# Query turns ahead of the gate projection in a fused cross-attention and feed-forward kernel

## What was changed

In TensorE's loop the stage of the four query turns stands ahead of the stage of the gate projection. Nothing else differs; the same instructions run with the same semaphores.

```diff
                 t.run(project_up, -7)
                 t.run(xq_turn, -6)
+                t.run(q_turn, 0)
                 t.run(project_gate, -6)
-                t.run(q_turn, 0)
                 t.run(down, -9)
                 t.run(sum_keys, -3)
```

## What the kernel has to compute

```python
x = x + attention(ctx, layernorm(x), b, seq_len)      # 16 heads of 8, keys = ctx[..., :128]
def bitlinear(x, w): return einsum('bsi,oi->bso', act_quant(x), weight_quant(w))
def ffn(x, w_gate, w_up, w_down):                     # 128 -> 512 -> 128
    gate = silu(bitlinear(x, w_gate))
    up = bitlinear(x, w_up)
    return bitlinear(gate * up, w_down)
x = x + ffn(layernorm(x), w_gate, w_up, w_down)
```

## The kernel as it stood

| what | value |
|---|---|
| time, median of 3 runs (lowest to highest) | 189.76 us (189.6 to 189.91) |
| span of the profiled execution | 189.2 us |
| TensorE matmul busy | 145.8 us (77%) |
| VectorE busy | 145.7 us (77%) |
| ScalarE busy | 135.5 us (72%) |
| GpSimd busy | 108.2 us (57%) |
| chain that ended last, by engine | TensorE 69%, ScalarE 10%, issue 7%, VectorE 6%, DMA 4% |
| idle time of TensorE before the gate projection, for `xqT` | 11.4 us in all, 31 matmuls |

### Profiler output for the unedited kernel

The page is one execution under the profiler, slowest core; times in us unless marked ns, Lnnn a source line. Parts: engine busy times, 40 slices in busy tenths (PEclk is TensorE's granted clock), DMA queues, the critical chain, the costliest instruction groups (busy, mean ns, idle before and its releaser), DMA issues.

```text
span 189.2 us, 6135 instructions
## 1 busy us (share of the span) xinstructions
PE 145.8 (77%) x1878; PEld 92.6 (49%) x1907; DVE 145.7 (77%) x709; ACT 135.5 (72%) x235; POOL 108.2 (57%) x273
## 2 busy tenths in 40 slices
PE   0077987888888888888888888888888888674541
PEld 0043564445555555555555555555555554442231
DVE  2534056588898989899989898988888888999861
ACT  2255778888888888888888888888888887743210
POOL 5255336557676757676767676767675455555120
PEclk9999999999999999999999999999999999999555
DMA  1999950000000000000000000000000000000100
GB/s 40 300 321 325 326 192 2 5 0 3 16 17 14 17 16 17 16 19 16 14 17 14 19 14 17 16 21 14 17 14 17 16 17 17 14 16 17 31 14 28
DMA packets 12944, 9.59 MB, mean 51 GB/s; under 512 B 1008, under 2 KB 12272, under 8 KB 12912
## 3 DMA queue, kind: packets, MB, share of 16 engines
q1 hardware_dynamic: 11424, 8.39, 15.0%
q10 hardware_dynamic: 1488, 0.80, 1.5%
HBM read 7.09 MB, written 2.10 MB: 49 GB/s over the span
## 4 chain that ended last, share of the span: by engine, by line
PE 69%; ACT 10%; issue 7%; DVE 6%; DMA 4%; ACTq 1%; POOL 0%; DVEq 0%; POOLq 0%
PE scores L711 19%; PE outs L728 16%; PE turned L688 8%; PE gates L762 6%; PE turned L787 5%; PE gates L754 5%; ACT xqT L572 4%; DMA w_raw<-in_w_up 4%; PE ups L799 4%; ACT kT L538 4%; PE gates L700 3%; DVE silu_g L973 1%; ACT probs L555 1%; PE ups L800 1%; PE ups L651 1%
## 5 line engine op out<-in xcount | busy, mean ns | idle before, releaser
L555 ACT ACTIVATE probs<-scores,bias_all 128x2048 f32<-128x2048 f32 x32 | 62.8, 1963 | 0.0
L711 PE MATMUL scores<-qT,kT 32*128 32x512 f32 x256 | 38.4, 670 | 1.4 <-ACT probs L555 1.1
L728 PE MATMUL outs<-probs,v_ones 128*32 128x128 f32 x1024 | 34.6, 276 | 0.8 <-issue 0.8
L688 PE MATMUL turned<-ident_f,q_apart 128*128 128x128 f32 x128 | 21.2, 292 | 11.1 <-POOL q_apart L412 9.9
L456 POOL TENSOR_SCALAR hr<-h,h_fac 128x512 f32<-128x512 f32 x32 | 22.2, 692 | 11.5 <-issue 6.5
L438 POOL TENSOR_SCALAR xc<-x_all,neg 128x128 f32<-128x128 f32 x32 | 12.0, 376 | 29.1 <-DVE x_fac L966 27.9
L728 PEld LDWEIGHTS outs<-probs,v_ones 128*32 128x32 f32 x1024 | 26.1, 109 | 4.7 <-issue 2.0
L412 POOL TENSOR_SCALAR q_apart<-x_all,neg,rstd 128x128 f32<-128x128 f32 x32 | 14.3, 447 | 20.5 <-PE turned L688 19.8
L973 DVE SCALAR_TENSOR_TENSOR silu_g<-tanh_g,gates 128x512 f32<-128x512 f32 x32 | 21.9, 686 | 3.7 <-ACT tanh_g L581 1.9
L983 DVE SCALAR_TENSOR_TENSOR h<-ups,prod_s,silu_g 128x512 f32<-128x512 f32 x32 | 23.7, 741 | 0.0
L581 ACT ACTIVATE tanh_g<-gates,gate_s 128x512 f32<-128x512 f32 x32 | 22.1, 689 | 2.1 <-PE gates L762 2.1
(11 more groups left out here) (89 smaller groups left out, 293.1 us busy)
## 6 DMA issues: line engine op xcount, KB each, us to landing
ctx_all<-in_ctx SPq DMA_DIRECT2D x1, 2048.0 KB, 15.2
result<-x_all SPq DMA_DIRECT2D x32, 64.0 KB, 1.5
ctx_all<-in_ctx SPq DMA_DIRECT2D x1, 1024.0 KB, 11.7
ctx_all<-in_ctx SPq DMA_DIRECT2D x2, 256.0 KB, 7.0
ctx_all<-in_ctx SPq DMA_DIRECT2D x1, 512.0 KB, 9.5
x_all<-in_x SPq DMA_DIRECT2D x1, 512.0 KB, 9.2
x_all<-in_x SPq DMA_DIRECT2D x2, 128.0 KB, 5.8
w_raw<-in_w_gate ACTq DMA_DIRECT2D x1, 256.0 KB, 6.8
```

The lines of the kernel that those rows point to most:

```text
L555: act.activation(probs[:, p, :, :].rearrange("p h q -> p (h q)"), scores[:, :], ACT.Exp, bias=bias_all[:, t.at(k)], scale=SCALE).then_inc( ...
L688: last = pe.transpose(turned[:, 128 * j:128 * (j + 1)], q_apart[:, p, 128 * j:128 * (j + 1)], ident_f[:, :])
L711: last = pe.matmul(scores[:, 512 * g:512 * (g + 1)], kT[rows, p, :], qT[rows, p, :], start=True, stop=True)
L728: last = pe.matmul(sums_ps[32 * c:32 * (c + 1), 128 * r:128 * (r + 1)], pair[:, 32 * i:32 * (i + 1)], probs[:, p, 2 * (4 * r + c) + i, :], ...
```

## Expected

TensorE's chain of 4.76 us a turn was the limit, then the silu and key turn circle at about 4.61; 25 to 26 turns times 0.15 is 3.8 us, 189.8 less 3.8 gives 186.0 us, between 184.6 and 187.9.

## Timing with the edit

The kernel now needs 0.84% less time.

With the query turns ahead of the gate projection the kernel took 187.68 us (median of 20 runs) where the kernel before took 189.57 us in runs beside it: ratio 0.9916, interval 0.9889 to 0.9943, so about 1.6 us (1.1 to 2.1). The ratio is taken over runs in the chip's faster state and is not the quotient of the two medians. It is faster, by less than half of the 3.8 us forecast. A second comparison, in which the kernel before took 191.1 us, gave 0.9883, interval 0.9828 to 0.9939.

A forecast was written before the change was run, and what follows sets the result against it.

The forecast's parts named there:

- The hole at the gate: TensorE stands still 0.29 us a turn while ScalarE copies the turned tokens; query turns placed ahead of the gate fill it.
- the 0.35 us that the forecast gave for TensorE alone: TensorE's own work per steady turn was to shrink by about 0.35 us, not all of which could be cashed.
- Another circle: Two other loops of waits, over exponential and scores and over silu and key turn, were to cap the gain at 0.15 us.
- The circle that the forecast named: Exponential, tanh, silu, key turn, copies: 0.20 us of room, about 0.15 after a handover, so a turn falls to about 4.61.
- the room over the scores: Between the exponential's end (101.47) and the scores' start (101.71): 0.24 us, 0.20 after a handover of 0.04.
- The count: Turns holding both a gate and query turns: 26, of which 25 to 26 gain 0.15 us each, 3.8 us in all.
- The feared wake-up loss: TensorE, asleep before the key turn, wakes 0.15 us late each turn; time stays about 189.7 us; within 0.2% given 0.06.

## Looking back

### Why the forecast had the mechanism and not the size

**The hole at the gate was real, and the change closes it: right.** Before, TensorE stood still in each steady turn while ScalarE copied the turned tokens. After, the query turns fill that time: TensorE's idle time ahead of the gate fell from 11.4 to 2.2 us over the whole span, and the copy is out of the chain of waits. With half of the exponential and the attention scaling left out of both kernels, the same change took a turn from 4.76 to 4.40 us, 0.36 us, which is the whole hole and the 0.35 us that the forecast gave for TensorE alone.

**Another circle (a closed loop of waits between engines) stops the gain: right. Which one and how soon: wrong.** This is the main cause of the outcome. In the full kernel a turn fell from 4.76 to 4.67 us only, because the exponential then closes it: the exponential must end before the next scores start, and the next exponential starts behind a copy that comes five TensorE stages after those scores. Leaving out the attention scaling on VectorE left the turn at 4.67 us and put this circle into the chain of waits. Leaving out half of the exponential brought it to 4.60. The circle that the forecast named, over silu and the key turn, was about 0.02 us from closing: silu's end to the key turn's load was 0.09 us in the kernel after, against 0.07 where that load did wait for silu (in a kernel with the key turn moved ahead of the turns of the quantised product).

**The step that failed is the room over the scores.** The forecast read 0.24 us between the exponential's end and the scores' load in the kernel before, took off 0.04 us for the handover, and so kept 0.20 us; it named silu and the key turn as the tighter circle, with 0.15. The only 0.04 in the rows that it cited belongs to another pair, the copy of the tokens and the gate. Behind the exponential the handover measured 0.11 us in the kernel after (end 99.34, load 99.45) and 0.12 us with the scaling left out, where TensorE had nothing else in hand. The trace of the kernel before had this size too: over all its turns the gap from the exponential to the scores' load is never below 0.11 us (39.77 to 39.88 in an early turn, where TensorE stood waiting), and from silu to the key turn's load never below 0.07. The scores also end 1.17 us after their load when they start from a wait (99.45 to 100.62), against 1.14 us when they follow the sums without one. So 0.24 less 0.11 less 0.03 is 0.10 us of room, and 0.09 was gained; silu's 0.20 less 0.07 is 0.13, so the order of the two circles was wrong and not only their sizes. The Trainium skill, Perfetto Trace Analysis, in its section on DVE and Act engine instructions, says that the profiler's end of an instruction lies ahead of the moment at which its semaphore is visible to other engines. The traces agree, with 0.04 to 0.12 us from the end to the start it releases; they show too that the gap depends on the pair and on where it stands: with the exponential split in two, the score matmuls that waited in the middle of their stage began 0.04 us behind the second half. None of these runs settles why the whole exponential's gap is the longest.

**A circle the forecast did not price at all.** The down projection writes the PSUM bank that VectorE's h product reads, so it waits for that product. In the kernel after, the product ends at 97.93 us and the down weights' load begins at 98.00. Its limit is 4.60 us a turn, shown by halving the exponential. In the full kernel the exponential's circle is longer, so this one cost nothing there: leaving out the attention scaling, which brings the product forward, left the turn at 4.67 us, as did moving the product one place earlier; moving it later made the turn 4.92.

**The count was a little high.** The forecast took 25 to 26 turns. The trace has 23 turns of 4.76 us that became 4.67; the first three intervals (5.52, 4.64 and 4.67 us before) and the last ones hardly changed. 23 turns of 0.092 us make 2.1 us, which is what the steady stretch lost, against a timed gain of 1.6 us (1.1 to 2.1). Head and drain differ from one execution to the next by more than that rest: in two profiles of the kernel after the first copy of turned tokens stands at 31.05 and 32.08 us, and the drain takes 32.7 and 33.2.

**The feared wake-up loss** at the key turn, which was to keep the time at 189.7 us, did not come: the key turn's load followed the turns ahead of it by 0.18 us after (100.55 to 100.73) as by 0.19 us before (102.78 to 102.97).

### What to carry to other kernels

Work moved into a hole is worth the hole only up to the next circle, so list every wait of the engine that gains time, the waits for shared PSUM banks too, and take each one's room with the handover of that very pair, which is at most the smallest gap that the pair shows anywhere in the trace: here 0.04 us borrowed from another pair, for 0.11 and a restart of 0.03, turned 0.10 us of room into 0.20. Where several circles lie within 0.1 us, shortening one shows nothing; leave out parts of the others until one engine's own work is all that is left (here 4.67, 4.60 and 4.40 us), and you have the order of the limits. The chain of waits names one releaser: in the kernel after it named TensorE's sums, though the scores' load began only 0.03 us ahead of the sums' end (99.45 and 99.48) where nothing holding it gave 0.07 (101.71 and 101.78, before), and it was the exponential that held the turn.

### What the runs showed of the hardware

- The four score matmuls on 32 rows each (eight instructions) overlap: 0.67 us each on the mean, 1.14 us for all. With a wait between the two pairs the second pair alone took 1.13 us from its load to its end, as long as all four together. The Trainium skill, TensorE: Matmul & The Clock Gate, Part 3 (Packing small matmuls), says that matmuls in different row groups of the array run at the same time; the trace agrees.
- TensorE's recorded busy time rose by 5.8 us (145.8 to 151.6) with 1878 matmul records in both traces and a granted clock of 1.00 (2.4 GHz) between 50 and 150 us in both. The query turns take 0.60 us of the chain directly behind the token turn and 0.44 us behind the gate, while the gate takes 0.22 us behind the query turns and 0.39 us from a standstill; the sum is nearly the same (0.82 and 0.83 us). Part of what looks like a longer stage is thus a start that used to be counted with its neighbour.
